# A recurrent mixer and its expert stage: decay products first, a normalisation without the division, weight halves at other places

### What is the reference?

```python
def _mlstm_head(q, k, v, ig, fg, eps=1e-06):          # 4 heads of width 32; k = v = ctx
    log_f = jax.nn.log_sigmoid(fg)
    cs = concatenate([0, cumsum(log_f)])
    log_d = where(tri(s), (cs - cs.T)[1:, 1:] + ig.T, neg)
    m = max(log_d, axis=-1);  d = exp(log_d - m)
    c = q @ (k.T / sqrt(dh)) * d
    n = maximum(sum(c, axis=-1), exp(-m))
    return c / (n + eps) @ v
var = mean(square(h), axis=-1)                          # per head
h = h * rsqrt(var + 1e-06) * (1.0 + rms_scale)
...
logits = x_flat @ router_w                              # 8 experts, top 2
gate_vals, gate_idx = top_k(logits, 2); gate_w = softmax(gate_vals)
h = gelu(einsum('nd,edf->enf', x_flat, w1) + b1)
res = x_flat + einsum('enf,efd->end', h, w2) + b2
y = einsum('end,ne->nd', layernorm(res) * gamma + beta, gates)
```

### Which lines change?

In the mixer, all four heads' decay products stand ahead of the weighted products and read 128 partitions of which four hold data (the others are filled with zeros at the start); one warm-up product follows each weighted head after the first. The squares are taken by ScalarE from the undivided sums, and the epsilon is multiplied with the squared divisor instead of dividing by it; the root is ScalarE's and a reciprocal VectorE's. The values' projection is made before the keys', and one packing of keys moves behind the next layer norm's variance. Pieces 0 to 3 get only the high half from ScalarE (0 and 1 ahead of the exponentials), and the scaled low half from VectorE.

```diff
...
-    def make_hi(self, nc, act, p, part=0, parts=1):
+    def make_hi(self, nc, act, p, part=0, parts=1, scale=True):
 
         _, _, n, at = self.pieces[p]
         if part == 0:
             act.wait_ge(self.s_piece[p % RING], 16 * (p // RING + 1))
         a, b = n * part // parts, n * (part + 1) // parts
         piece = self.k.ring[:, p % RING, a:b]
-        nc.scalar.activation(self.k.w_hi[:, at + a:at + b], piece, ACT.Copy, scale=W_SCALE)
-        ins = nc.scalar.activation(piece, piece, ACT.Copy, scale=W_SCALE)
+        ins = nc.scalar.activation(self.k.w_hi[:, at + a:at + b], piece, ACT.Copy, scale=W_SCALE)
+        if scale:
+            ins = nc.scalar.activation(piece, piece, ACT.Copy, scale=W_SCALE)
         if part == parts - 1:
             ins.then_inc(self.s_hi, 1)
...
+    def scale_lo(self, nc, dve, p):
+
+        _, _, n, at = self.pieces[p]
+        dve.wait_ge(self.s_hi, p + 1)
+        nc.vector.scalar_tensor_tensor(self.k.w_lo[:, at:at + n], self.k.ring[:, p % RING, 0:n], W_SCALE, self.k.w_hi[:, at:at + n],
+                                       ALU.mult, ALU.subtract).then_inc(self.s_lo, 1)
...
-        for name, dst in (("first", k.first), ("first_rows", k.first_rows), ("consts", k.consts), ("l1x", k.w["l1x"])):
+        self.whole(nc, sp, "first", k.first, d["first"])
+        sp.wait_ge(k.s_eps, 1)
+        sp.dma_start(k.first_rows[0:4, :], d["first_rows"]).then_inc(self.s["first_rows"], 16)
+        for name, dst in (("consts", k.consts), ("l1x", k.w["l1x"])):
             self.whole(nc, sp, name, dst, d[name])
         for p in range(RING):
...
         def log_decay(r):
             lg = lg_bank(r)
-            sel = k.head_row[0:NH, r * P:(r + 1) * P]
-            nc.tensor.matmul(lg[:, 0:N], sel, ntop, start=False, stop=False, skip_group_check=True)
-            nc.tensor.matmul(lg[:, N:W3], sel, ntop[:, P:N], start=False, stop=True, skip_group_check=True).then_inc(s_lg, 1)
+            sel = k.head_row[:, r * P:(r + 1) * P]
+            nc.tensor.matmul(lg[:, 0:N], sel, rows, start=False, stop=False, skip_group_check=True)
+            nc.tensor.matmul(lg[:, N:W3], sel, rows[:, P:N], start=False, stop=True, skip_group_check=True).then_inc(s_lg, 1)
 
         def weigh(r):
             pe.wait_ge(s_c, r + 1)
@@ -298,16 +314,18 @@
         pe.wait_ge(L.s["first_rows"], 16)
         pe.wait_ge(s_ntop, 1)
         log_decay(0)
+        for r in range(1, NH):
+            log_decay(r)
         pe.wait_ge(s_em, 1)
         pe.wait_ge(s_cols, 1)
         turn(1, em)
-        log_decay(1)
         pe.wait_ge(s_v, 1)
         for r in range(NH):
             weigh(r)
-            if r + 2 < NH:
-                log_decay(r + 2)
-        prep.tensor(pe)
+            if r:
+                warm_up(nc, k, 1, 4 + r)
+        for p in prep:
+            p.tensor(pe)
 
...
         nc.scalar.activation(k.tanh_g[:, :], k.g_all, ACT.Tanh).then_inc(k.s_tanh, 1)
+        L.make_hi(nc, act, 0, scale=False)
         act.wait_ge(s_top, 1)
         nc.scalar.activation(em, m_, ACT.Exp, scale=-1.0).then_inc(s_em, 1)
+        L.make_hi(nc, act, 1, scale=False)
         act.wait_ge(s_cols, 1)
...
-            if r:
-                L.make_hi(nc, act, r - 1)
-        L.make_hi(nc, act, NH - 1)
         nc.scalar.preload_act_table_set("sqrt_and_others")
+        L.make_hi(nc, act, 2, scale=False)
+        act.wait_ge(s_n, 1)
+        nc.scalar.activation(squares, out[:, :, :, 0:HD], ACT.Square).then_inc(s_sq, 1)
+        L.make_hi(nc, act, 3, 0, 2, scale=False)
+        act.wait_ge(s_ss, 1)
+        nc.scalar.activation(ss, ss, ACT.Sqrt).then_inc(s_rs, 1)
+        L.make_hi(nc, act, 3, 1, 2, scale=False)
         act.wait_ge(L.s["consts"], 16)
-        prep.scalar(act)
+        for p in prep:
+            p.scalar(act)
...
-        for p in range(2):
-            L.make_lo(nc, pool, p)
-        pool.wait_ge(s_ss, 1)
-        nc.gpsimd.tensor_tensor(ss, ss, k.mhalf[:, 0:T * NH], ALU.pow).then_inc(s_rs, 1)
...
+        dve.wait_ge(k.s_fill, 1)
         nc.vector.tensor_scalar(ntop, top, -1.0, None, ALU.mult).then_inc(s_ntop, 1)
         half = 2 * NH
         dve.wait_ge(s_tp, 1)
         nc.vector.tensor_copy(k.small[:, 0:half], cols_psum[:, 0:half]).then_inc(s_cols, 1)
+        L.scale_lo(nc, dve, 0)
         dve.wait_ge(s_tp, 2)
         nc.vector.tensor_copy(k.small[:, half:2 * half], cols_psum[:, half:2 * half])
         for r in range(NH):
@@ -383,18 +406,21 @@
             if r >= 2:
                 dve.wait_ge(s_o, r - 1)
             nc.vector.scalar_tensor_tensor(cT[r % 2], k.ps[:, r, 0:W3], SCALE, dT[r % 2], ALU.mult, ALU.mult).then_inc(s_c, 1)
+        L.scale_lo(nc, dve, 1)
         dve.wait_ge(s_o, NH)
-        st.link(dve, nc.vector.tensor_tensor(n_, out[:, :, :, HD], emT, ALU.max))
+        summed = out[:, :, :, 0:HD]
+        at = k.attn[:, :, :].rearrange("p t (h e) -> p t h e", h=NH)
+        flat = n_.rearrange("p t h -> p (t h)")
+        nc.vector.tensor_tensor(n_, out[:, :, :, HD], emT, ALU.max).then_inc(s_n, 1)
+        dve.wait_ge(s_n, 1)
         st.link(dve, nc.vector.tensor_scalar(n_, n_, 1e-6, None, ALU.add))
-        st.link(dve, nc.vector.reciprocal(n_, n_))
-        at = k.attn[:, :, :].rearrange("p t (h e) -> p t h e", h=NH)
-        st.link(dve, nc.vector.tensor_tensor(at, out[:, :, :, 0:HD], n_.unsqueeze(3).to_broadcast([P, T, NH, HD]), ALU.mult))
-        st.link(dve, nc.vector.tensor_tensor(sq, k.attn[:, :, :], k.attn[:, :, :], ALU.mult))
+        nc.vector.scalar_tensor_tensor(flat, flat, HD * 1e-6, flat, ALU.mult, ALU.mult)
+        dve.wait_ge(s_sq, 1)
         st.link(dve, nc.vector.tensor_reduce(ss, sq.rearrange("p t (h e) -> p (t h) e", e=HD), X_AXIS, ALU.add))
-        nc.vector.tensor_scalar(ss, ss, HD * 1e-6, None, ALU.add).then_inc(s_ss, 1)
-        st.link(dve, nc.vector.tensor_tensor(k.attn[:, :, :], k.attn[:, :, :], rms.unsqueeze(1).to_broadcast([P, T, D]), ALU.mult))
-        prep.vector(dve)
+        nc.vector.tensor_tensor(ss, ss, flat, ALU.add).then_inc(s_ss, 1)
+        nc.vector.tensor_tensor(at, summed, rms.rearrange("p (h e) -> p h e", h=NH).unsqueeze(1).to_broadcast([P, T, NH, HD]), ALU.mult)
         dve.wait_ge(s_rs, 1)
+        st.link(dve, nc.vector.reciprocal(ss, ss))
         r4 = ss.rearrange("p (t h) -> p t h", h=NH).unsqueeze(3).to_broadcast([P, T, NH, HD])
         st.link(dve, nc.vector.tensor_tensor(at, at, r4, ALU.mult))
...
+    def turned_scalar(self, act):
+        nc, k = self.nc, self.k
         act.wait_ge(k.ln_tp, T * (self.ln + 1))
         nc.scalar.activation(k.xh[:, :], k.ps[:, 7, 0:N], ACT.Copy).then_inc(self.s_xh, 1)
         nc.scalar.activation(k.xnT[:, :], k.ps[:, 7, 0:N], ACT.Copy).then_inc(k.ln_T, 1)
-        nc.scalar.preload_act_table_set("exp_and_others")
+        nc.scalar.preload_act_table_set("gelu_and_others" if self.kind == "softmax_top" else "exp_and_others")
...
-        if self.kind == "sigmoid":
+        if self.kind == "softmax_top":
+            self.nc.scalar.activation(self.ex, self.ex, ACT.Tanh).then_inc(self.s_exp, 1)
...
-        if self.kind != "sigmoid":
+        if self.kind == "softmax_top":
+
+            nc.vector.tensor_tensor(self.one, self.top[:, :, 0], self.top[:, :, 1], ALU.subtract)
+            st.link(dve, nc.vector.tensor_tensor(self.ex, logits, self.top[:, :, 0:1].to_broadcast([P, T, E]), ALU.subtract))
+            nc.vector.scalar_tensor_tensor(self.ex, self.one.unsqueeze(2).to_broadcast([P, T, E]), 0.5, self.ex,
+                                           ALU.mult, ALU.add).then_inc(self.s_arg, 1)
...
+        if self.kind == "softmax_top":
+            st.link(dve, nc.vector.scalar_tensor_tensor(pm, ex, 1.0, self.mask, ALU.add, ALU.mult))
+            nc.vector.tensor_scalar(k.G[:, :, 0:E], pm, 0.5 * scale, None, ALU.mult).then_inc(self.s_G, 1)
+            dve.wait_ge(self.s_G, self.at)
+            return
...
-        f.inputs_scalar(act, prep)
+        ln_std(nc, k, act, ln)
+        for p in prep:
+            p.scalar(act)
+        f.turned_scalar(act)
         f.exp_scalar(act)
...
-                    L.make_hi(nc, act, 4 + i // 8, i // 2 % 4, 4)
+                if i % 2 and 1 <= e < 7:
+                    L.make_hi(nc, act, 4 + (e - 1) // 2, (i // 2 - 2) % 4, 4)
...
         for e in range(E):
+            if e + 2 < E:
+                residual(e + 2)
             pool.wait_ge(s_var, e + 1)
             nc.gpsimd.tensor_tensor(frs[e % 2], frs[e % 2], k.mhalf[:, 0:T], ALU.pow).then_inc(s_rs, 1)
-            if e + 2 < E:
-                residual(e + 2)
-            if e in (0, 1, 3, 5):
-                L.make_lo(nc, pool, 2 + (e + 1) // 2)
+            if 3 <= e < 7:
+                for half in range(2):
+                    L.make_lo(nc, pool, 4 + (e - 3) // 2, 2 * ((e - 3) % 2) + half, 4)
...
-        ln_vector(nc, k, dve, ln, prep)
+        ln_vector(nc, k, dve, ln, prep, packs)
         f.pads_vector(dve)
         f.inputs_vector(dve)
         f.pick_vector(dve)
```

(76 more changed lines are left out.)

### Where does the old version spend its time?

The page is one execution under the profiler, slowest core; times in us unless marked ns, Lnnn a source line. Parts: engine busy times, 40 slices in busy tenths (PEclk is TensorE's granted clock), DMA queues, the critical chain, the costliest instruction groups (busy, mean ns, idle before and its releaser), DMA issues.

```text
span 288.7 us, 4672 instructions; the slowest of 8 cores (283.8 to 288.7 us)
## 1 busy us (share of the span) xinstructions
PE 239.8 (83%) x1716; PEld 167.3 (58%) x1716; DVE 170.2 (59%) x508; ACT 160.0 (55%) x286; POOL 53.6 (19%) x60
## 2 busy tenths in 40 slices
PE   7789879995768879999996698778787798779866
PEld 2378469891334458999884354345344595344455
DVE  2623737998896265655555884346943445793582
ACT  3479598781435766749715156363466651556530
POOL 5023309762060001455700000000000000000000
PEclk9965899997988999999999579995999899999988
DMA  6999102799230000593000000000000100000000
GB/s 139 309 328 328 50 23 65 195 307 321 82 107 38 2 0 2 153 287 93 0 0 2 0 0 2 0 0 19 2 0 14 26 0 2 1 0 2 1 2 18
DMA packets 7104, 21.09 MB, mean 73 GB/s; under 512 B 1188, under 2 KB 3620, under 8 KB 6440
## 3 DMA queue, kind: packets, MB, share of 16 engines
q1 hardware_dynamic: 7080, 20.78, 23.8%
HBM read 19.99 MB, written 0.13 MB: 70 GB/s over the span
## 4 chain that ended last, share of the span: by engine, by line
PE 47%; DVE 29%; ACT 11%; issue 6%; DMA 4%; POOL 1%; SPq 1%; DVEq 0%; ACTq 0%
PE ps L769 10%; PE ps L510 9%; DVE small L1326 8%; PE ps L1187 4%; PE ps L1173 4%; PE ps L1147 4%; DMA consts<-in_consts 2%; PE ps L744 2%; DMA ring<-in_l1f_up 2%; PE ps L1122 1%; ACT P L1287 1%; PE ps L115 1%; PE ps L1196 1%; PE ps L554 1%; DVE Qs L1309 1%
## 5 line engine op out<-in xcount | busy, mean ns | idle before, releaser
L174 POOL TENSOR_TENSOR w_lo<-ring,w_hi 128x1024 f16<-128x1024 f32 (+2 forms) x23 | 35.4, 1553 | 65.9 <-ACT ring L165 55.9
L1287 ACT ACTIVATE P<-ps 128x1024 f32<-128x1024 f32 x32 | 31.4, 1022 | 25.9 <-PE ps L1173 25.9
L1326 DVE TENSOR_REDUCE small<-ps 128x2 f32<-128x512 f32 x64 | 41.4, 687 | 6.8 <-PE ps L1147 6.6
L510 PE MATMUL ps<-x_hi,w_hi 128*128 128x256 f16 x129 | 35.5, 275 | 3.5 <-ACT P L586 2.0
L1147 PE MATMUL ps<-KZ,Qs 128*128 128x256 f16 x128 | 25.9, 306 | 12.6 <-DVE small L1326 7.4
L510 PE MATMUL ps<-x_lo,w_hi 128*128 128x256 f16 x129 | 35.4, 275 | 0.0
L510 PE MATMUL ps<-x_hi,w_lo 128*128 128x256 f16 x129 | 35.4, 275 | 0.0
L769 PE MATMUL ps<-w_down,PH 128*128 128x128 f32 x224 | 31.9, 291 | 0.8 <-DVE PH L863 0.6
L103 PE MATMUL ps<-NM 128*128 128x512 f16 x103 | 28.9, 418 | 4.2 <-DVE small L634 3.1
L769 PEld LDWEIGHTS ps<-w_down,PH 128*128 128x128 f32 x224 | 29.4, 204 | 2.2 <-DVE PH L863 1.2
L843 DVE SCALAR_TENSOR_TENSOR P<-ps,PL 128x512 f32<-128x512 f32 (+1 forms) x23 | 15.5, 679 | 17.5 <-PE ps L510 14.4
(11 more groups left out here) (271 smaller groups left out, 400.1 us busy)
## 6 DMA issues: line engine op xcount, KB each, us to landing
ring<-in_l1f_up SPq DMA_DIRECT2D x9, 512.0 KB, 5.0
w_down<-in_l1f_dn SPq DMA_DIRECT2D x1, 2304.0 KB, 18.7
ring<-in_l0f_up SPq DMA_DIRECT2D x4, 512.0 KB, 10.1
w_down<-in_l0f_dn SPq DMA_DIRECT2D x1, 2048.0 KB, 19.8
l0f_aux<-in_l0f_aux SPq DMA_DIRECT2D x1, 1108.0 KB, 14.3
gating<-in_gating SPq DMA_DIRECT2D x1, 1056.0 KB, 8.5
w_down<-in_l2f_dn SPq DMA_DIRECT2D x1, 1024.0 KB, 8.3
ring<-in_l2f_up SPq DMA_DIRECT2D x2, 512.0 KB, 7.3
```

Source lines behind the costliest of these rows:

```text
L174: ins = nc.gpsimd.tensor_tensor(self.k.w_lo[:, at + a:at + b], self.k.ring[:, p % RING, a:b], self.k.w_hi[:, at + a:at + b], ALU.subtract)
L510: ins = nc.tensor.matmul(out, w[:, at:at + P], x[:, :], start=(n == 0), stop=(n == 2))
L1287: nc.scalar.activation(k.P32[:, u % 4, :], s, ACT.Exp, scale=self.scale).then_inc(self.s_ex, 1)
L1326: nc.vector.tensor_reduce(self.mx[:, g % 2, :, j], k.ps[:, j % 2, :].rearrange("p (t n) -> p t n", t=T), X_AXIS, ALU.max).then_inc(self.s_ ...
```

### What were the times without the change?

| what | before |
|---|---|
| time, median of 3 runs (lowest to highest) | 299.85 us (289.3 to 301.45) |
| the profiled execution: its time, its span | 290.43 us, 288.7 us |
| mean granted TensorE clock, core 4 / the slowest core | 0.946 / 0.923 |
| PE / DVE / ACT / POOL busy, share of the span | 83% / 59% / 55% / 19% |
| norm steps L391, L392 (DVE, 128x256), L349 (POOL) | 0.42, 0.43, 1.75 us |
| Gelu L586, 128x256; weight half L164, 128x1024 | 0.49 us; 1.05 us |
| ring<-in_l0f_up, 512 KB, issue to landing | 10.1 us |

### What was predicted before the run?

It took TensorE as the mixer's bound. Mixer 3.7 us less, expert stage 2.5 us less and attention 0.4 us more gave 5.8 us less, from 290.4 us to about 284 us, range 278 to 292 us.

### Faster or slower?

The kernel now needs 2.8% less time.

The changed kernel takes 281.89 us as the median of 6 runs, beside 290.11 us before (6 runs); the ratio is 0.9716, 95% interval 0.9672 to 0.9759, so about 8.2 us less. In both kernels, and in some of the experiments, single runs near 300 us occur, in which one die ran slower: the medians count them, the ratios and the ranges in brackets leave them out.

The account below looks back on a forecast made before the run.

Parts of the forecast that it names:

- Heads, forecast 3 us less: Mixer's four heads: with all decay products first, TensorE has no gap before the weighted products; 3 us less was taken.
- a clock that stays up (5 less): Mixer: TensorE's clock stays at its upper level until the weighted products; the heads end near 21 us, 5 us less.
- one that falls (1 less): Mixer: TensorE's clock falls as in the kernel before; the heads end near 25 us, 1 us less.
- Normalisation, forecast 2.2 us less: Mixer's normalisation: without the division, GpSimd's power and the key packing, 3.4 us where it took 5.6, 2.2 less.
- Forecast 1.5 us given back ahead of the transposes: After the normalisation: packing gives 0.5 us back in the next layer norm; owed key projections and warm-up products eat 1.
- The three mixer terms: Mixer: heads 3 us and normalisation 2.2 us less, minus 0.5 and 1 us given back, 3.7 us less.
- Expert stage, forecast 2.5 us less: Expert stage: 1.28 us table load off the first Gelu's path, first sum 0.8 us sooner still, freed stalls 0.5 us.
- The weight halves beside the first attention's exponentials cost 0.4 us.: First attention: making weight halves beside the exponentials was claimed to cost 0.4 us.
- the strongest way to a slower kernel: Mixer: ScalarE's weight copies ahead of the exponentials wait for unlanded pieces, clock stays low, attention's exponentials slip; slower: chance 0.07.
- The 297 us named for that case: Whole kernel's time if ScalarE's weight copies wait for pieces that have not landed: 297 us.

### Why was the prediction right, and which step was wrong?

The forecast was 284 us (its terms give 5.8 us less, so 284.6 us or 2.0% less); measured was 281.9 us, 2.8% less. The main cause is the mixer: its four heads take 8.5 us instead of 11.5 us and its normalisation 2.8 us instead of 5.6 us. The stage figures here are means over the eight cores of one profiled execution each; they add up to 9.35 us less, beside a forecast of 5.8 us and 8.2 us between the medians.

- **Heads, forecast 3 us less: 3.1 us less.** That the number came out is luck in part. It was a middle between a clock that stays up (5 less) and one that falls (1 less), with no reason for the one or the other, and the cores turned out a mixture: two with the clock up took 7.2 us (4.4 less), the slowest 10.1 us (1.4 less). The reason it gave was the order of the products alone, which brings 0.3 us; the zeros in the filled rows, without which the clock falls, it did not price. Before, TensorE's granted clock went to half (1.2 of 2.4 GHz) between 14.8 and 16.7 us and stayed there for 13.6 us on all eight cores; over 14 to 28 us it was 0.57 as a mean. After, it is 0.83: in the mixer two cores never fall, the others for 3 to 10 us. Neither half of the change does that alone. With the new order but four-row products the clock is 0.54 and the heads take 11.3 us; with filled rows but the old order (and no warm-up products) it is 0.72 and they take 10.7 us, 8.2 to 13.0 over the cores. Alone they are worth 0.3 and 0.8 us, together 3.1 us. The warm-up product behind each head but the first is worth nothing: without it the heads take 8.0 us and the kernel 281.6 us. The Trainium skill ("TensorE: Matmul & The Clock Gate", What's actually happening) says that a monitor sets this clock by how busy the engine has been recently; the trace agrees as to the two levels, but the busy time that the profile counts does not tell the cases apart: on one core it was 13.17 of 14 us both with filled rows (clock 0.76) and with four (0.52).
- **Normalisation, forecast 2.2 us less: 2.8 us less.** With the division, the squares on VectorE and the power on GpSimd put back, it takes 5.1 us and the kernel 285.3 us. The power alone kept VectorE waiting for 1.6 us. The other 0.5 us was the key packing in its middle, which waited for ScalarE. The prediction took TensorE for the bound of the whole mixer; in fact the chain that ended last ran, from the last exponentials on (23.1 us on core 6), through ScalarE's four weight conversions of 0.94 us, the key copies and this packing. The change takes two of these conversions and the packing away there. How much of the mixer's gain needs that was not measured by itself.
- **Forecast 1.5 us given back ahead of the transposes, by the key packing and by what TensorE still owes: 1.0 us.** On three cores the stretch from the layer norm to the transposes grows by 0.4 us only (1.8 to 2.2 us), on three others by 1.7 us, and there TensorE's debt counts: on core 2 the chain goes through the key projections (3.17 us) and nine warm-up products (1.94 us) right up to the transposes. The three mixer terms together: forecast 3.7 us less, measured 4.9.
- **Expert stage, forecast 2.5 us less: 2.5 us less** (1.25 from transposes to the first Gelu, 0.7 to the first sum, 0.6 behind it; the last two, put down to the weight halves that moved, were not tested alone). With the exponential and its 1.28 us table load back, the first Gelu is 1.06 us later and the kernel takes 284.0 us. The Trainium skill ("ScalarE: Activation LUTs", What ACT_TABLE_LOAD costs) gives about 1283 ns a load, and the trace agrees; a drain of about 1380 ns that it adds for every switch does not show, as the Gelu starts 1.29 us after the load (30.13 and 28.84 us).
- **The step that failed: "The weight halves beside the first attention's exponentials cost 0.4 us."** That stage becomes 1.9 us shorter, 2.3 us better than forecast, which is most of the 3.5 us between the forecast (5.8) and the sum of the stages (9.35). Only ScalarE's added work was counted. But ScalarE had room, and by making piece 7's high half late it cuts GpSimd's 5.05 us of low halves in two. Uncut, that stretch ran over three VectorE steps of eight elements, which took 0.36, 0.73 and 0.60 us where they take 0.17, 0.18 and 0.20; TensorE waited for them for 1.3 us and then ran at half its clock for 3.4 us. With piece 7 made ahead of the attention, so that GpSimd's stretch is whole again, the slow steps come back on seven cores, the clock's fall behind them on four and the 29.2 us of the stage on five (mean 28.8 us, now 27.35), and the kernel takes 283.7 us. The two cores with the slow steps and no fall take 28.5 us. That the wait makes the clock fall is therefore not shown, only that the fall follows it on most cores. The Trainium skill ("SBUF — State Buffer", Who interferes with whom) says that a VectorE instruction with two inputs in SBUF contends with a GpSimd instruction that reads SBUF; the trace agrees for the 0.60 us one. The other two read one input each and were slowed as well, for a reason that no run here isolates; the reductions beside it, which read PSUM alone, kept their 0.64 us (2.54 us for four).

What the prediction named as the strongest way to a slower kernel, a wait for weight pieces ahead of the exponentials, shows on core 6 with 1.2 us for one piece, at a place where ScalarE had time: that core's heads took 7.2 us, the least of all. The 297 us named for that case did not come about.

### What carries over to other kernels?

Where the granted clock falls in a chain of thin products, look at two things together, how the products lie in time and how many rows they read; here either alone brought under 1 of 3.1 us. When work is moved between engines, ask not only which engine gets longer but whose stretch is cut: here the worth lay in an interruption of GpSimd. Follow the chain to the end of a stage before calling an engine its bound: here it changed from TensorE to ScalarE in the second half of the mixer. Read the granted clock of every core and not of one, since it falls at other times on each.

### What was not expected of the hardware?

- Four-row float32 products, in the same order and beside the same work, left the clock at 0.50 to 0.63 on all eight cores over 14 to 28 us; with 124 rows of zeros added, 0.64 to 1.00, though a pair of full-clock products takes no longer (on core 6 the first two pairs took 0.67 us each before, 0.67 and 0.60 us after).
- The spread over cores: before, the heads took 11.5 to 11.6 us on each; after, 7.2 to 10.1 us, by where the clock fell.
- A VectorE step of eight elements can take 0.73 us instead of 0.18 beside GpSimd's subtractions, and 3.4 us of half clock followed on TensorE, though not on every core.
